# Layer-1 finish and table 2 as one pipeline over groups of four node blocks, in a four-layer graph network

**Profile.** One profiled execution on the slowest core, in us unless ns is written; L12 is line 12 of the kernel. 1 busy time (PEld: TensorE's weight loads), 2 busy tenths in 40 slices (PEclk: granted clock), 3 DMA queues, 4 the chain that ended last, 5 costly groups with the idle time before them and its releaser, 6 DMA issues. The chain is left out here.

```text
span 4519.7 us, 80555 instructions
## 1 busy us (share of the span) xinstructions
PE 3175.7 (70%) x16714; PEld 2096.2 (46%) x16715; DVE 3009.0 (67%) x8615; ACT 1876.6 (42%) x5456; POOL 3019.1 (67%) x3117
## 2 busy tenths in 40 slices
PE   6477777776267777777763877777756588787785
PEld 6355544545134343434442555555533355555554
DVE  3477777766556666666686777777735577767775
ACT  1255555555156566566661000000004455555555
POOL 4577777774477777777704777777751777777773
PEclk6588888887578888888885999999968688888886
DMA  6233343344223323323401222222230333333332
GB/s 146 78 111 110 110 110 110 112 113 91 70 73 83 82 73 82 83 71 81 79 5 45 53 53 54 53 53 53 53 38 26 89 84 83 83 83 88 86 85 39
DMA packets 164154, 347.72 MB, mean 77 GB/s; under 512 B 57474, under 2 KB 85180, under 8 KB 163425
## 3 DMA queue, kind: packets, MB, share of 16 engines
q0 software_dynamic: 99712, 209.49, 21.2%
q1 hardware_dynamic: 64096, 135.18, 9.2%
HBM read 305.32 MB, written 39.92 MB: 76 GB/s over the span
## 5 line engine op out<-in xcount | busy, mean ns | idle before, releaser
L386 POOL DMA_INDIRECT gath<-table,idx_ring x1416 | 1377.4, 973 | 466.4 <-issue 404.8
L386 POOL DMA_INDIRECT A<-table,idx_ring x1416 | 1361.9, 962 | 431.7 <-issue 397.8
L855 DVE TENSOR_TENSOR A<-A,ps 128x133 f32 (+3 forms) x1664 | 593.7, 357 | 829.6 <-PE ps L1012 343.1
L1012 PE MATMUL ps<-weighted,onehot 128*128 128x133 f32 (+2 forms) x4160 | 860.9, 358 | 177.8 <-DVE onehot L665 149.7
L986 PE MATMUL ps<-A 128*128 128x384 bf16 (+1 forms) x4200 | 827.3, 352 | 0.0
L1012 PEld LDWEIGHTS ps<-weighted,onehot 128*128 128x128 f32 x4160 | 656.3, 215 | 333.0 <-issue 188.9
L628 DVE TENSOR_TENSOR A<-ps,node_no 128x3200 bf16<-128x3200 f32 x170 | 592.2, 3483 | 44.2 <-PE ps L963 42.9
L986 PEld LDWEIGHTS ps<-A 128*128 128x128 bf16 x4200 | 434.4, 104 | 299.5 <-issue 76.1
L665 DVE TENSOR_SCALAR onehot<-iota_row,dst_step 128x128 f32<-128x128 f32 x2096 | 471.8, 297 | 72.8 <-issue 66.3
L253 POOL DMA_INDIRECT gath<-table,idx_step x128 | 135.5, 1059 | 468.6 <-DMA table<-hs 170.5
L578 ACT COPY idx_ring<-idx_step 128x32 int32 (+1 forms) x104 | 22.6, 218 | 927.5 <-DMA A<-table,idx_ring 424.9
(11 more groups left out here) (399 smaller groups left out, 3973.1 us busy)
## 6 DMA issues: line engine op xcount, KB each, us to landing
A<-hot_rows SPq DMA_DIRECT2D x52, 512.0 KB, 3.7
dst_hi<-hot_rows SPq DMA_DIRECT2D x52, 512.0 KB, 3.6
gath<-table,idx_ring POOLq DMA_INDIRECT x1416
A<-table,idx_ring POOLq DMA_INDIRECT x1416
A<-dst_rows SPq DMA_DIRECT2D x26, 512.0 KB
dst_hi<-dst_rows SPq DMA_DIRECT2D x26, 512.0 KB
hot_rows<-A SPq DMA_DIRECT2D x26, 512.0 KB
hot_rows<-dst_hi SPq DMA_DIRECT2D x26, 512.0 KB
```

What stands on the lines that cost most here:

```text
L386: pool.indirect_dma_start(ring[q][:, s, 0:width], None, table, bass.IndirectOffsetOnAxis(ap=idx_ring[:, q, s:s + 1], axis=0)).then_inc(row ...
L855: dve.tensor_tensor(a, a, group_sums(h, g), ALU.add).then_inc(flushed, 1)
L1012: mm = pe.matmul(group_sums(h, j // GROUP), hots[s], rhs, start=(j % GROUP == 0), stop=(j % GROUP == GROUP - 1))
```

**Starting point.**

- median of 3 runs: 4506.03 us (4502.62 to 4512.47)
- the profiled execution's own time: 4521.52 us
- its span in the trace: 4519.7 us
- PE busy: 3175.7 us, 70%
- VectorE (DVE) busy: 3009.0 us, 67%
- ScalarE (ACT) busy: 1876.6 us, 42%
- GpSimd (POOL) busy: 3019.1 us, 67%
- mean granted TensorE clock: 0.831 of full

**Computes.**

```python
h = relu(layernorm(x))
x = x + L0(h)
h = relu(layernorm(x))
# layer 1: agg[n, 3, 128] = softmax-weighted sums of h[src] @ W over the edges of n (a self loop among them)
x_gat = agg.reshape(n, H * OUT) + gat_bias
y = x_gat @ lin_W + lin_b
g = h + y
x = x + (g - mean(g)) * rsqrt(var(g) + 1e-5) * ln_g + ln_b
h = relu(layernorm(x))
# layer 2, for k in 0..7
norm = dis[src] * dis[dst]            # dis = 1 / sqrt(degree + 1)
coeff = softmax(h @ W_dict + b_dict)
total += relu(segment_sum((h @ W[k])[src] * norm, dst) + b[k]) * coeff[:, k]
x = x + total
```

**Modification.** The products of the weights (V, and the bias row of the linear layer) are computed in the stage that makes table 1. There the row `L1_b`, the last addend of the layer norm, is added to `xs` as well, and eight gathers of layer 1 are issued within the stage (AHEAD 0 before). The finish of layer 1 and the making of table 2 are one stage behind one barrier: four parts (`means`, `moments_of_y`, `add_to_x`, `coefs`) run on VectorE as a software pipeline over seven groups of four blocks. TensorE adds `hs` and the bias in PSUM, by an identity matmul and a three-row matmul. ScalarE takes the roots of each group and writes the rows of table 2, ReLU and `dis` in one activation. Each group's rows go out by a DMA of their own. The coefficients' softmax comes behind the table, and AHEAD of layer 2 goes from 12 to 24.

```diff
-AHEAD = {0: 64, 1: 0, 2: 12, 3: 16}
+AHEAD = {0: 64, 1: 8, 2: 24, 3: 16}
...
             def _(sp):
                 sp.dma_start(wnat[:], L1_W).then_inc(a1_in, 16)
...
+                sp.dma_start(lin.rearrange("p (h o) -> p h o", h=H1), L1_lW.rearrange("(h c) o -> c h o", h=H1)).then_inc(f1_in, 16)
+                with nc.allow_non_contiguous_dma("three columns"):
+                    sp.dma_start(gb_col.unsqueeze(2), L1_gb.rearrange("(h c) -> c h", h=H1).unsqueeze(2)).then_inc(f1_in, 16)
+                sp.dma_start(lb3, L1_lb.unsqueeze(0).broadcast_to([3, D])).then_inc(f1_in, 16)
+                sp.dma_start(bias_row[:], L1_b.unsqueeze(0).broadcast_to([P, D])).then_inc(f1_in, 16)
                 write_table(sp, 1, tab[:, :, 0:D + H1], (a1_seed, 1), a1_table)
+            @block.gpsimd
+            def _(pool):
+                pool.wait_ge(a1_table, 16)
+                first_rows(pool, 1, 0, AHEAD[1])
...
+                dve.wait_ge(f1_in, 64)
+                dve.tensor_tensor(xs[:], xs[:], per_feature(bias_row[:]), ALU.add)
...
             def _(act):
+                act.wait_ge(f1_in, 64)
+                act.copy(gb_wide.rearrange("p (h m) -> p h m", h=H1), gb_col.unsqueeze(2).broadcast_to([P, H1, P])).then_inc(f1_wk, 1)
+                act.wait_ge(f1_wt, 1)
+                act.copy(whT, ps[:, 7, 0:384]).then_inc(f1_wk, 1)
                 std_root(act, a1_root, a1_rooted)
...
                 sp.dma_start(bd_bc, L2_bd.unsqueeze(0).broadcast_to([P, K2])).then_inc(a2_in, 16)
-                write_table(sp, 2, hs[:], (a2_scaled, 1), a2_table)
+                for g in range(TG):
+                    b0, b1 = 4 * g, min(4 * g + 4, NB)
+                    sp.wait_ge(a2_rows, g + 1)
+                    sp.dma_start(tables[2][b0 * P:b1 * P, :].rearrange("(b p) w -> p b w", p=P), hs[:, b0:b1, :]).then_inc(a2_table, 16)
...
-                pool.wait_ge(a2_table, 16)
+                pool.wait_ge(a2_table, 16 * TG)
                 first_rows(pool, 2, 0, AHEAD[2])
...
+                def means(g):
+                    for b in blocks4(g):
+                        dve.wait_ge(f1_scaled, b + 1)
+                        for k in range(H1):
+                            mean = acc[:, b, k * D:(k + 1) * D]
+                            last = dve.scalar_tensor_tensor(out=mean, in0=hs[:, b, :], scalar=loop_w[:, k, b:b + 1], in1=mean,
+                                                            op0=ALU.mult, op1=ALU.add)
+                        last.then_inc(f1_mean, 1)
+
+                def moments_of_y(g):
+                    dve.wait_ge(f1_y, min(4 * g + 4, NB))
+                    for b in blocks4(g):
+                        last = dve.bn_stats(stats[:, b, :], y_of(b))
+                    link(dve, last)
+                    for b in blocks4(g):
+                        last = dve.bn_aggr(moments[:, b, :], stats[:, b, :])
+                    link(dve, last)
+                    dve.tensor_scalar(root_y[:, cols4(g)], moments[:, cols4(g), 1], LN_EPS, None, ALU.add).then_inc(f1_root_y, 1)
+
+                def add_to_x(g):
+                    dve.wait_ge(f1_rooted_y, g + 1)
+                    link(dve, dve.reciprocal(rec_y[:, cols4(g)], root_y[:, cols4(g)]))
+                    for b in blocks4(g):
+                        last = dve.scalar_tensor_tensor(out=hs[:, b, :], in0=y_of(b), scalar=moments[:, b, 0:1], in1=g_bc,
+                                                        op0=ALU.subtract, op1=ALU.mult)
+                    last.then_inc(f1_used, 1)
+                    dve.wait_ge(f1_used, g + 1)
+                    for b in blocks4(g):
+                        last = dve.scalar_tensor_tensor(out=xs[:, b, :], in0=hs[:, b, :], scalar=rec_y[:, b:b + 1], in1=xs[:, b, :],
+                                                        op0=ALU.mult, op1=ALU.add)
+                    link(dve, last)
+                    for b in blocks4(g):
+                        last = dve.bn_stats(stats[:, b, :], xs[:, b, :])
...
+                parts_of_stage = (means, moments_of_y, add_to_x, coefs)
+                for t in range(TG + len(parts_of_stage) - 1):
+                    for lag, part in enumerate(parts_of_stage):
+                        if 0 <= t - lag < TG:
+                            part(t - lag)
...
+                def rows(g):
+                    act.wait_ge(f1_coefs, g + 1)
+                    for b in blocks4(g):
+                        last = act.activation(hs[:, b, :], xs[:, b, :], ACT.Relu, scale=scale_x[:, b:b + 1], bias=shift_x[:, b:b + 1])
+                    last.then_inc(a2_rows, 1)
...
+                for t in range(TG + 3):
+                    for b in range(4 * t, 4 * t + 4):
+                        if b + 4 < NB:
+                            scale(b + 4)
+                        if b < NB:
+                            keep(b)
+                    if 0 <= t - 1 < TG:
+                        act.wait_ge(f1_root_y, t)
+                        act.activation(root_y[:, cols4(t - 1)], root_y[:, cols4(t - 1)], ACT.Sqrt).then_inc(f1_rooted_y, 1)
+                    if 0 <= t - 2 < TG:
+                        act.wait_ge(f1_root_x, t - 1)
+                        act.activation(root_x[:, cols4(t - 2)], root_x[:, cols4(t - 2)], ACT.Sqrt).then_inc(f1_rooted_x, 1)
+                    if 0 <= t - 3 < TG:
+                        rows(t - 3)
...
+                for b in range(NB):
+                    if b + 1 < NB:
+                        turn(b + 1)
+                    if b % 4 == 0 and b >= 12:
+                        pe.wait_ge(f1_used, b // 4 - 2)
+                    pe.matmul(y_of(b), ones_parts, bias_parts, start=True, stop=False)
+                    pe.matmul(y_of(b), ident[:], hs[:, b, :], start=False, stop=False)
+                    pe.wait_ge(f1_kept, b + 1)
+                    for k in range(H1):
+                        mm = pe.matmul(y_of(b), aggT[:, (b % 2) * 384 + k * P:(b % 2) * 384 + (k + 1) * P], V[:, k * P:(k + 1) * P],
+                                       start=False, stop=(k == H1 - 1))
+                    mm.then_inc(f1_y, 1)
```

More of the change, by code:

```diff
@@ L1606, in build_gnn @@
         node_vals = scal[:, 2 * H1:4 * H1, :]
+        lin = A2[:, 2816:3200]
+        gb_col = A2[:, 3200:3203]
+        gb_wide = A2[:, 3328:3712]
+        whT = A2[:, 3712:4096]
+        lb3 = A2[0:3, 0:D]
+        bias3 = A2[0:3, D:2 * D]
+        bias_cut = A2[0:3, 2 * D:3 * D].bitcast(BF16).rearrange("p (j n) -> p j n", j=2)
+        V = wnat[:]
+        bias_parts = scal[:].rearrange("p k b -> p (k b)")[0:3, 336:336 + D // 2].bitcast(BF16)
+        ones_parts = dst_vals[0:3, BODY * 2 * H1:BODY * 2 * H1 + P // 2].bitcast(BF16)
+        f1_in, f1_wt, f1_wk, f1_v = sem("f1_in"), sem("f1_wt"), sem("f1_wk"), sem("f1_v")
         with nc.Block() as block:
@@ L1641, in _ @@
                 dve.tensor_copy(WS[:, :, H1:2 * H1], by_head)
+                dve.wait_ge(f1_in, 64)
+                dve.tensor_tensor(xs[:], xs[:], per_feature(bias_row[:]), ALU.add)
+                dve.memset(ones_parts, 1.0)
+                dve.wait_ge(f1_v, 1)
+                link(dve, dve.tensor_tensor(bias3, lb3, ps[0:3, 5, 0:D], ALU.add))
+                for j in range(2):
+                    link(dve, dve.tensor_copy(bias_cut[:, j, :], bias3))
+                    link(dve, dve.tensor_tensor(bias3, bias3, bias_cut[:, j, :], ALU.subtract))
@@ L1643, in _ @@
+                link(dve, dve.tensor_scalar(bias_parts, bias3, ident[0:3, 2:3], None, ALU.mult))
+                for j in range(2):
+                    link(dve, dve.scalar_tensor_tensor(out=bias_parts, in0=bias_cut[:, j, :], scalar=ident[0:3, j:j + 1], in1=bias_parts,
+                                                       op0=ALU.mult, op1=ALU.add))
             @block.scalar
             def _(act):
+                act.wait_ge(f1_in, 64)
+                act.copy(gb_wide.rearrange("p (h m) -> p h m", h=H1), gb_col.unsqueeze(2).broadcast_to([P, H1, P])).then_inc(f1_wk, 1)
@@ L1645, in _ @@
+                act.wait_ge(f1_wt, 1)
+                act.copy(whT, ps[:, 7, 0:384]).then_inc(f1_wk, 1)
                 std_root(act, a1_root, a1_rooted)
                 keep_blocks(act, hT, a1_turned, a1_kept)
+                act.wait_ge(a1_u, 1)
+                act.wait_ge(f1_v, 1)
+                act.copy(V, ps[:, 6, 0:384])
             @block.tensor
             def _(pe):
-                turn_blocks(pe, hs, a1_norm, a1_turned, a1_kept)
-                pe.wait_ge(a1_kept, TG)
-                node_products(pe, hT, U, 2 * H1, (a1_u, 1), a1_done, per_bank=NB)
@@ L1654, in build_gnn @@
-        acc = row_pass(1, H1 * D + 2 * H1)
[L1657 to L1747, removed]
@@ L1748, in _ @@
+                pe.wait_ge(a1_in, 48)
                 for k in range(H1):
@@ L1750, in _ @@
                 mm.then_inc(f1_wt, 1)
-                pe.wait_ge(f1_wk, 1)
+                pe.wait_ge(f1_in, 64)
+                pe.wait_ge(f1_wk, 2)
                 for k in range(H1):
```

(138 more changed lines are left out.)

1 line of the change is left out of this document (removed).

**Predicted.** GpSimd's gather issue was taken to set the end of pass 2. VectorE's new finish (59 us of groups, plus 1, 7 and 3) would land the table near 2386, starting gathers 38 us sooner: 4468 us, between 4455 and 4486.

**After the run.** Run time went down by 1.3%.

The kernel after takes 4451.95 us (median of 4 runs, 4450.78 to 4454.33); the kernel before, on the same chip, 4509.07 us (4 runs, 4502.62 to 4512.47). The ratio is 0.9867, with a 95% interval of 0.9854 to 0.9881: about 60 us less by the ratio, 57 by the medians.

What follows compares the result with a forecast made beforehand.

Steps and rivals of the forecast that it cites:

- The finish runs through VectorE, and GpSimd stands idle until the table has landed: Finish of layer 1: VectorE's step-by-step chain takes 105 us; GpSimd idles until the table lands at 2424.4 us.
- About 9 us a group, the last rows ready 70 us after the start of the finish, landed 4 us later: New finish: six groups and a single block make 59 us on VectorE; rows ready near 2382, landed near 2386.
- ScalarE's first scaling: Start of the new finish: 7 us set aside for starting while ScalarE scales the first blocks.
- The products of the weights take 9 us off ahead of the first mean: Head of layer 1's finish: moving the weights' products away removes 9 us from VectorE's path.
- The sum of the forecast: New finish: 59 us of groups, 1 for the barrier, 7 for starting, 3 for draining; first gather 38 us sooner.
- 24 gathers early in pass 2 cost nothing, as GpSimd sets the pace; eight early ones in pass 1 gain nothing: Early gathers: AHEAD 24 delays pass 2's start by 15 us at no cost; stage 1's gains and losses cancel.
- milder case: Pass 2: if TensorE and VectorE set its pace, its later start leaves about 25 us of gain, 4481 us.
- Slower, if ScalarE and VectorE waited for each other in every round: New finish: ten rounds of 12 us instead of 59 in all, gather at about 2435, 4517 us; slower given 0.02.
- The new work in the stage that makes table 1 gains and loses a few us: nothing: Stage 1: a few us of gathers gained and about as many lost, so no net effect.

**Why the prediction was right in its path and missed part of the gain.**

The forecast was 4468 us, between 4455 and 4486, faster with 0.94. The kernel took 4451.95 us instead of 4509.07: faster, by 57 us where 38 were forecast, 3 us outside the range. The main cause of the outcome is the new finish of layer 1: from the last gather of the pass over layer 1 (pass 1) to the first gather from table 2 it takes 131.1 us instead of 171.5, which is 40 of the 57 us. The second cause was not forecast: pass 1, whose code the change does not touch, became some 10 to 15 us shorter (1061 and 1063 us in two traces with the new finish, 1072 to 1077 in three of the old kernel, one of them with the new numbers of early gathers), because ten more instructions ahead of it moved VectorE's loop to another place in its stream of instructions.

- *The finish runs through VectorE, and GpSimd stands idle until the table has landed.* Right. GpSimd's first gather from table 2 was released by the last store of the table in both traces, and pass 2 kept its length (930.7 us before, 932.2 after), so that the earlier start came through to the end.
- *About 9 us a group, the last rows ready 70 us after the start of the finish, landed 4 us later.* Right: 9.0 us a group in the middle of the stretch, VectorE's last operation for the table 70 us after the start, the first gather 74.0 us after it (2287.90 to 2361.86) where it was 112.6. Of the 70 us VectorE was busy for 58.0, where 59 were forecast, and idle for 11.9, where 11 were set aside; but most of that idle time was for TensorE (7.3 us), and not for ScalarE's first scaling, as forecast.
- *The products of the weights take 9 us off ahead of the first mean.* Too much: in the new finish the first mean starts 2.9 us after the start instead of 8.75, so 5.9 us went. The other 2.9 us of the old stretch were small operations ahead of the products, which stay. The sum of the forecast does not use the 9 us, so nothing came of it. As a term of its own it would have been wrong: with the products moved alone and the finish left step by step, the finish became only 2.4 us shorter, since the chain behind the first mean took 2 us longer. The other edits of the finish carry about 38 of the 40 us together.
- *24 gathers early in pass 2 cost nothing, as GpSimd sets the pace; eight early ones in pass 1 gain nothing.* Right. With the old numbers put back into the new kernel it took 4455.73 us, the same ratio of 0.987 to the kernel before; with the new numbers in the old kernel the ratio was 0.9995 [0.9984, 1.0006]. After its eight gathers GpSimd stood at the end of the stage for 2.8 us, and the ninth came 114.5 us after the last gather of pass 0, against 115.5 in the new kernel without early ones and 111.5 in the old one. (The forecast's milder case, a gain of 25 us at 4481 us, should read 23 and 4483: 38 less 15.)
- *Slower, if ScalarE and VectorE waited for each other in every round.* It did not come: in 70 us VectorE waited 1.5 us for ScalarE and 7.3 us for TensorE.
- *The new work in the stage that makes table 1 gains and loses a few us: nothing.* This is the step that failed. The stage itself did stay the same to within 4 us, but the forecast left out what added instructions do to the code behind them: it left pass 1 as it was, and pass 1 became 11 us shorter (1072.3 to 1061.2). At the jump back of the loop of pass 1, VectorE stood for 2.6 us, and in the old kernel a second time, for 2.3 us, after one operation, waiting for nothing that the records show. That second stall is gone in the new kernel: in 980 us of pass 1 VectorE had 11 idle times of over 1 us ahead of the operations that open an iteration, 28.8 us in all, instead of 22 and 51.9 us. GpSimd, whose gaps in the passes the forecast read as its own issue, was waiting for VectorE's buffers after those stalls, four times in the second half of the pass, 1.0 to 2.7 us each. In the eight traces taken of the two kernels and their variants, its idle time between gathers over the whole pass came to 256 to 266 us in the four with the second stall, and to 250 to 252 us in the four without.

That the place of the loop is the cause is shown in both directions. Ten one-element writes put ahead of the loop in the old kernel, with nothing else changed, gave 0.9971 [0.9957, 0.9985] of its time: 28.3 us idle, pass 1 1063.6 us. In the new kernel 247 such writes, which put the loop 256 instructions behind its old place, brought back the stalls (52.0 us idle) and made pass 1 1085.5 us, longer than in the old kernel. Of the 24.3 us that they added to pass 1, 14.0 are longer idle time of GpSimd; the rest is longer gathers, whose cause is open. In the same 980 us of pass 1 the queue that carries instructions moved 81 or 82 packets in the four traces with the long pass and 71 or 72 in the four with the short one.

That the stall is a fetch of code is an inference: it lies at the loop's jump, it depends on the place of the code alone, and the packets of instructions go with it. The Trainium skill, in "Runtime: NRT & Kernel Launch", section "Instruction fetch mechanics", says that a taken branch whose target is not in the window held on the engine has to wait for a fetch; the place of the stall and its return after a shift of 256 instructions, the length that the page gives for one block, agree with it, though a length that divides 256 would do so as well. The page calls the cost of crossing a block mostly hidden; at this jump it was not hidden: the traces show 2.4 to 3.1 us each time, and 1.7 to 2.4 us for the second stall. Which transfer the second stall waits for the records do not show.

What stays open: which edit of the finish carries how much of the 40 us. No run separated the groups from the work that went to other engines or behind the table. VectorE's stretch from the start of the finish to the table is 35.2 us shorter, and 23.2 of these are work that it no longer does there (58.0 us instead of 81.2). Some 12 us are less waiting, and in the old kernel 13 us of its waiting were for the coefficients' products, which now come behind the table. How much the overlap of the groups adds to that is not shown.

Open, too, is the rest of the 57 us: between the means of the traces with the old and the new finish and loop place, finish (40.0 us) and pass 1 (12.6 us) make about 53. The rest lies in the start-up, pass 0, pass 3 and the stage ahead of it, and these vary among executions of any of the kernels (pass 0 from 1002.9 to 1018.4 us, pass 3 from 968 to 978); no cause was separated there. Nor was the higher mean granted clock of TensorE (0.839 instead of 0.831) separated from the stalls that went away.

**What to carry to other kernels.**

Where one engine idles until a whole table is made, ask of the engine that makes it how long it works and how long it waits: here 23 of the 35 us came from work taken off it and some 12 from waiting. Its operations per group, times the groups, plus a fill and a drain, gave the length of the new stretch to within 1 us. A step taken off the head of such a chain can bring less than its own length: the products alone, 5.8 us of the old chain, brought 2.4 us. When an edit changes the time of a loop that it does not touch, compare the idle time at the first operations of an iteration in both traces before looking for contention; a few idle instructions put ahead of the loop tell whether its place in the stream is the cause.

**What the runs showed of the hardware that was not expected.**

A jump back in VectorE's loop of 555 instructions cost 2.4 to 3.1 us at each of the 11 jumps in 980 us of pass 1. With the start of the loop at instruction 1224 or 1480 a second stall of 1.7 to 2.4 us followed each time, one operation later; at 1226 or 1234 none did. Pass 2 kept its length (929.6 to 932.2 us) in all traces, though the added instructions lie ahead of its loop as well. The instruction queue's packets hold 8.2 KB each (2.42 MB in 295 packets). Part of the longer pass 1 lay in the gathers themselves. The groups by line of GpSimd, 1190 to 2230 us, before:

```profile
L386 POOL DMA_INDIRECT gath<-table,idx_ring x384 | 378.3, 985 | 123.3 <-issue 100.3 <-DVE a_edge L822 11.7 <-DVE weighted L822 5.5
```

and after:

```profile
L386 POOL DMA_INDIRECT gath<-table,idx_ring x384 | 373.1, 972 | 117.0 <-issue 101.1 <-DVE a_edge L822 5.2 <-DVE weighted L822 4.6
```

The same 384 gathers have 6.3 us more idle time ahead of them in the kernel before, and also 5.2 us more of busy time (985 ns each instead of 972); why an issue lasts longer there was not tried.
